# Bucket counts of an edge sort: a VectorE sum in place of TensorE identity products

**Profile.** The page is one execution under the profiler, slowest core; times in us unless marked ns, Lnnn a source line. Parts: engine busy times, 40 slices in busy tenths (PEclk is TensorE's granted clock), DMA queues, the critical chain, the costliest instruction groups (busy, mean ns, idle before and its releaser), DMA issues. The chain is left out here.

```text
span 4585.2 us, 80295 instructions
## 1 busy us (share of the span) xinstructions
PE 3536.3 (77%) x23736; PEld 3254.9 (71%) x23736; DVE 2391.9 (52%) x6078; ACT 968.8 (21%) x3630; POOL 2648.1 (58%) x2391
## 2 busy tenths in 40 slices
PE   1888888888888888789996666666666666667766
PEld 1887888888878888789996566666666666666665
DVE  3666666666666666577776234434343434343343
ACT  0333333333333333322221011111111111111111
POOL 1555555555555555411023777777777777777775
PEclk9777777777777777799998778788778887887787
DMA  8111121212111111188885333333333333333332
GB/s 288 71 75 75 73 77 72 78 71 77 72 75 75 75 75 75 75 293 283 282 283 168 103 111 106 110 106 111 106 110 107 111 106 110 106 111 106 108 109 82
DMA packets 209634, 539.56 MB, mean 118 GB/s; under 512 B 46204, under 2 KB 99708, under 8 KB 197053
## 3 DMA queue, kind: packets, MB, share of 16 engines
q1 hardware_dynamic: 62063, 254.46, 16.4%
q0 software_dynamic: 91328, 237.87, 16.0%
q10 hardware_dynamic: 56206, 46.80, 3.2%
HBM read 370.48 MB, written 168.47 MB: 118 GB/s over the span
## 5 line engine op out<-in xcount | busy, mean ns | idle before, releaser
L1277 POOL DMA_INDIRECT r_rows<-x_rows,r_index x1664 | 1570.9, 944 | 527.4 <-issue 483.8
L1295 PE MATMUL r_ps_sum<-r_hot,r_rows 128*128 128x128 f32 x3328 | 607.9, 339 | 664.6 <-DMA r_rows<-x_rows,r_index 664.0
L1295 PEld LDWEIGHTS r_ps_sum<-r_hot,r_rows 128*128 128x128 f32 x3328 | 518.6, 237 | 741.8 <-DMA r_rows<-x_rows,r_index 740.6
L716 POOL DMA_INDIRECT lines<-a_rows,a_target x476 | 524.7, 1102 | 623.9 <-ACT a_rows L859 552.8
L789 PE MATMUL a_ps_rows<-a_window,a_at_hot 128*128 128x128 f32 x3808 | 708.5, 349 | 82.7 <-DVE a_at_hot L958 79.1
L789 PEld LDWEIGHTS a_ps_rows<-a_window,a_at_hot 128*128 128x128 f32 x3808 | 648.3, 255 | 120.3 <-issue 113.1
L859 ACT ACTIVATE a_rows<-a_ps_rows,a_weight 128x128 f32<-128x128 f32 x1904 | 531.3, 371 | 697.7 <-PE a_ps_rows L789 697.7
L1375 DVE TENSOR_TENSOR ut<-ut,r_ps_sum 128x128 f32 x208 | 60.1, 289 | 1108.2 <-PE r_ps_sum L1295 1108.2
L1292 PE MATMUL r_ps_sum<-r_hot,r_attr 128*128 128x128 f32 x3328 | 592.9, 337 | 23.9 <-DVE r_hot L1359 22.8
L667 POOL TENSOR_TENSOR a_picked<-a_hot,a_own_rank 128x1372 f32<-128x1372 bf16 x119 | 447.9, 3764 | 241.9 <-DVE a_hot L915 235.9
L1292 PEld LDWEIGHTS r_ps_sum<-r_hot,r_attr 128*128 128x128 f32 x3328 | 551.5, 250 | 35.9 <-DVE r_hot L1359 23.8
(11 more groups left out here) (163 smaller groups left out, 3614.4 us busy)
## 6 DMA issues: line engine op xcount, KB each, us to landing
b_part<-lines SPq DMA_DIRECT2D x98, 1320.0 KB, 6.0
r_attr<-edge_attr_dram SPq DMA_DIRECT2D x207, 512.0 KB, 3.5
r_rows<-x_rows,r_index POOLq DMA_INDIRECT x1664
lines<-empty_line ACTq DMA_DIRECT2D x6, 4224.0 KB, 32.6
a_window<-x_dram SPq DMA_DIRECT2D x119, 64.0 KB, 1.8
lines<-a_rows,a_target POOLq DMA_INDIRECT x476, 2.8
b_xin<-x_dram ACTq DMA_DIRECT2D x97, 64.0 KB, 3.2
x_rows<-x_sb ACTq DMA_DIRECT2D x97, 64.0 KB
```

Source lines behind the costliest of these rows:

```text
L716: pool.indirect_dma_start(lines, bass.IndirectOffsetOnAxis(target[:, q, g:g + 1], 0), rows[:, q, g, :], None)\
L1277: pool.indirect_dma_start(rows[:, q, t, :], None, x1_rows, bass.IndirectOffsetOnAxis(index[:, q, t:t + 1], 0)).then_inc(rows_gathered[q], 16)
L1295: done = pe.matmul(ps_sum[u][:, 0:WIN], rows[:, 2 * u + h, t, :], hot[:, 2 * u + h, t, :], start=False, stop=h == 1 and t == HALF - 1)
```

**Old kernel.**

- time, median of 3: 4583.91 us (4583.86 to 4593.34)
- profiled execution, its own time: 4587.28 us
- span in the profile: 4585.2 us
- PE busy: 3536.3 us (77%)
- DVE busy: 2391.9 us (52%)
- POOL busy: 2648.1 us (58%)
- ACT busy: 968.8 us (21%)
- 1000 to 1200 us: PE, DVE, POOL, ACT busy: 178.72, 123.89, 106.08, 67.41 us
- 1000 to 1200 us: granted clock of PE: 0.78

**Computes.**

```python
def gnn0(x, row, col, vals, W, b):            # row = src, col = dst
    ax = segment_sum(vals[:, None] * x[col], row, num_segments=12500)
    return ax @ W + b

def gnn1(h, e_ij, src, dst, W1, b1, W2, b2, gamma, beta):
    u = segment_sum(h[src], dst, 12500) + segment_sum(e_ij, dst, 12500)
    out = relu(u @ W1 + b1) @ W2 + b2 + h
    return layernorm(out) * gamma + beta

x = layernorm(x + gnn0(x, src, dst, edge_weight, W, b))
x = layernorm(x + gnn1(x, edge_attr, src, dst, ...))
```

**Modification.** The 14 products of `hot` with the identity, accumulated in PSUM, are dropped from PE. DVE sums `hot` over its last axis (the 14 edges of a partition) into a new SBUF tile `summed`, in f32, and ACT reads its bf16 copy from there. In the loop, the sum for set n+2 stands on DVE between the second and the third node comparison (`heat`) of set n; the products stood on PE between the last `spread` and the third `fetch`.

```diff
+        summed = sb("a_summed", [P, B])
...
-            def count(m, u):
-                pe.wait_ge(hot_ready, m + 1)
-                for t in range(TILES):
-                    done = pe.matmul(ps_count[:, 0:B], ident[:], hot[:, u, :, t], start=t == 0, stop=t == TILES - 1)
-                done.then_inc(counts_summed, 1)
...
                 spread(n, q % 2, 3)
-                if has(n + 2):
-                    count(n + 2, q % 2)
                 fetch(n, q, 2, turn)
...
             def keep_counts(m):
                 act.wait_ge(counts_summed, m + 1)
-                act.activation(counts[:], ps_count[:, 0:B], ACT.Copy).then_inc(counts_ready, 1)
+                act.activation(counts[:], summed[:], ACT.Copy).then_inc(counts_ready, 1)
...
+            def counts_of(m, u):
+                dve.wait_ge(hot_ready, m + 1)
+                if not isinstance(m, int) or m > 0:
+                    dve.wait_ge(counts_ready, m)
+                dve.reduce_sum(summed[:], hot[:, u], AX.X).then_inc(counts_summed, 1)
...
                 heat(n, 0)
                 heat(n, 1)
+                if has(n + 2):
+                    counts_of(n + 2, q % 2)
                 if later:
                     targets_of(n + 1, (q + 1) % TURNS, turn + (q + 1) // TURNS)
                 heat(n, 2)
```

More of the change, by code:

```diff
@@ L813, in _ @@
             pe.wait_ge(made, 12)
-            count(0, 0)
             ranks(0)
             starts_of(0)
-            count(1, 1)
             lines_of(0)
@@ L982, in _ @@
             buckets_of(0, 0)
+            counts_of(0, 0)
             dve.wait_ge(made, 11)
@@ L992, in _ @@
             buckets_of(1, 1)
+            counts_of(1, 1)
             ranks_of(0)
```

**Estimate beforehand.** The prediction took the sort to be bound by a ring of waits between PE and DVE, no engine full. 1.70 us less about 0.45 us is 1.25 us per set; x 119 = 149 us; 4584 - 149 = 4435 us, range 4375 to 4530.

**Effect.** The kernel now needs 4.4% less time.

The kernel after takes 4385.69 us, median of four runs (4383.85 to 4386.35); the kernel before took 4584.69 us beside it. The ratio is 0.9561, 95% interval 0.9545 to 0.9578: 199 us less. All of it lies in the sort. The stage behind it issues its first load at 1947.3 us before and at 1746.0 us after, 201.3 us earlier, and the two later stages take what they took (2637.9 us from there to the end of the span before, 2638.3 us after).

What follows compares the result with a forecast made beforehand.

Steps and rivals of the forecast that it cites:

- The main cause: Sorting loop: 14 count products, 2.65 us on PE, delay the bucket totals; DVE's 1.70 us wait per set mostly goes.
- the ring: Sorting loop, 119 sets of some 15.3 us: PE and DVE hand work to each other, no engine full.
- The price on VectorE: New DVE reduction, 1.55 us, in the 1.94 us gap before the third comparison: costs nothing or a few tenths.
- The term that was mis-sized: DVE's wait for bucket totals after the fourth comparison: 1.70 us saved less about 0.45 us, 1.25 us per set.
- nothing given back: Case where the whole 1.70 us per set in the sort is gained: 202 us, giving 4382 us.
- The rival of the clock: TensorE's clock stays low all set; fetches and placing products stretch about 2.5 us, about 4680 us; slower in all 0.10.
- The smaller loss: New reduction slows GpSimd's multiplication running beside it in the sort; no size given; slower in all 0.10.

**Why the prediction was right.**

**The main cause.** It is the one that the prediction named. The 14 count products held TensorE's queue for 2.65 us between the last spread and the third fetch. The bucket totals stand behind them in that queue, and VectorE, which closes the ring of the sort, waited for the totals 1.68 us a set on average (1.33 and 2.01 us by turns). Without the products it waits 0.27 us. With the products put back and their sum read by nothing, the kernel took 0.9997 of the time of before (0.9987 to 1.0007): all 199 us were theirs, and none was the handover's over ScalarE. That their place ahead of the totals matters, and not their mere amount, is read from the timelines, where TensorE has no idle time from the first fetch to the totals, 7.59 us before and 6.18 us after; no run moved all 14 to another place.

**The price on VectorE.** The prediction put the new reduction at 1.55 us, by the elements of another reduction, and held it to be nearly free in VectorE's 1.94 us wait for TensorE. It takes 1.571 us and shows no cost: the first comparison and the place reduction behind the third lie 4.08 us apart before and after. This is a matter of place. With the reduction moved ahead of the first comparison the kernel took 4547.9 us, some 160 us more than after, though VectorE is busy only 59% of the span.

The Trainium skill (VectorE: DVE Perf Modes, section "The perf-mode tier table") gives `tensor_reduce` no faster mode for bf16. The traces agree: 1571 ns for 1372 bf16 elements is 1.15 ns each, 1777 ns for 1568 f32 elements is 1.13 ns each.

**The term that was mis-sized.** The prediction took VectorE's wait for the totals, 1.70 us per set, as the gain and gave back 0.45 us, for what would be left of a wait and for an overrun of the reduction: 1.25 us, 149 us in all, 4435 us. Of the wait 0.27 us is left, no overrun shows, and the stretch from the totals to the next set's first comparison got 0.29 us shorter, which the sum didn't have: 1.41 + 0.29 = 1.70 us a set, times 119 is 202 us, beside 199 us measured. The prediction's figure with nothing given back, 4382 us, is 4 us from the measured time by luck: two errors cancel, and the step from a turn of 15.36 us to one of 13.65 us, at both of which the ring runs in step with TensorE's clock (last section), happens to be as long as the old wait.

**The rival of the clock.** The prediction feared that without the dense products TensorE's clock would stay low for the whole set, and gave that 4680 us. It came in part, and the sum that led to 4435 us had nothing for it. The third fetch takes 1.81 us on average, at a granted clock of 0.52 in its first 1.5 us, where it took 1.07 us, and the second 2.02 us instead of 1.78 us: some 1 us of the 2.65 us is paid back there. The prediction let the third fetch start 2.4 us earlier in the set, but it starts 1.80 us earlier, by the timelines of one set: 5.41 us after the first comparison of node numbers instead of 7.21 us. The clock is high again, though, in the placing products and behind them, and there the eight passes of `lines_of`, short products behind the placing ones, take 0.97 us in every set instead of 1.36 us on average. The mean granted clock from 1000 to 1200 us went from 0.78 to 0.75, and the time fell all the same. What is left of the wait, 0.27 us, stands behind this slow third fetch: with ScalarE's copy of the counts, the other thing ahead of the totals, moved out of the way, the time stayed at 4385.27 us.

**GpSimd.** The smaller loss that the prediction named, a slower multiplication on GpSimd beside the new reduction, didn't come: the multiplication beside the reduction takes 3.76 us before and after.

**What fell.** The picture that each product ahead of the totals costs its own time is too simple. Four unread products put at the old place were expected to cost 90 us; the kernel took 4393.04 us, a ratio to before of 0.9569 against 0.9561 without them, with intervals that overlap. They delay the third fetch by 0.72 us, and the fetch, now at full clock, gives it back: the turn stays at 13.65 us.

**What to carry to other kernels.**

Read what a change is worth from the wait that it ends, not from the busy time that it moves: here 2.65 us of TensorE work per set were worth 1.70 us, and 1.57 us put on VectorE showed no cost where it stood idle and cost 1.37 us where it didn't. When work leaves an in-order queue, ask what stood behind it and who waits for that; and put the replacement into a wait that another engine sets. Work taken from TensorE can come back as a lower clock in the work that is left, so read the durations of the products that stay. And look whether the granted clock comes round once per turn of the loop: then a small change can vanish, as 0.7 us of products did here.

**What was not expected of the hardware.**

The turn of the ring doesn't follow TensorE's work smoothly. The mean turn over some 80 sets is 13.65 us, equal to within 0.001 us, in four kernels (after; four products more at one place; at another; ScalarE's copy moved), though up to 0.9 us of products come on top, and 15.36 us in the kernel before and in the one with the 14 unread products.

The granted clock goes along with this. Stretches cut where it changes: length, busy times, granted clock (the third figure from the end), first after, then before:

```profile
1003.40:1010.23 6.83, 5.96 (x31) 5.84 (x32) 6.30 (x10) 2.46 (x9) 4.77 (x2) 0.50 0.04 14
1010.23:1017.06 6.83, 5.74 (x51) 5.32 (x50) 4.78 (x14) 2.67 (x11) 3.42 (x3) 1.00 0.41 154
1017.06:1023.88 6.82, 6.04 (x31) 5.92 (x32) 6.29 (x9) 2.46 (x9) 4.76 (x2) 0.50 0.06 24
1023.88:1030.71 6.83, 5.64 (x51) 5.24 (x50) 4.65 (x14) 2.63 (x11) 3.41 (x3) 1.00 0.38 144
```

```profile
1000.66:1007.49 6.83, 5.88 (x47) 5.18 (x46) 4.24 (x11) 2.59 (x11) 2.87 (x3) 1.00 0.28 107
1007.49:1014.32 6.83, 6.33 (x38) 6.00 (x36) 3.09 (x6) 1.30 (x6) 4.28 (x2) 0.50 0.16 61
1014.32:1024.56 10.24, 9.29 (x78) 8.26 (x78) 7.03 (x17) 4.12 (x17) 4.41 (x4) 1.00 0.29 111
1024.56:1031.38 6.82, 5.95 (x35) 5.33 (x33) 4.81 (x9) 2.29 (x8) 4.78 (x2) 0.50 0.00 1
```

After, the clock is low (1.2 GHz) for 6.83 us and full (2.4 GHz) for 6.83 us. Together that is 13.65 us, one turn, and from 400 to 1500 us its rises all lie 13.65 us apart. Before, it comes round in 30.72 us, which is two turns of 15.36 us. That is why the eight passes of `lines_of` met the low clock in every other set:

```profile
1008.07 1.75 PE L756 MATMUL a_ps_start<-ones,a_steps 99*128 99x1 f32 x8
...
1023.40 0.97 PE L756 MATMUL a_ps_start<-ones,a_steps 99*128 99x1 f32 x8
```

In the kernel with four products at the old place the clock has the same 13.65 us, but stands otherwise to the set: it rises as the third fetch starts, and it falls earlier, so that the eight products of the first two spreads take 0.90 us there and 0.61 us after. So ring and clock run in step in these kernels. No run was made to test which of them holds the other; the same turn under unequal work speaks for the clock.

The Trainium skill (TensorE: Matmul & The Clock Gate, section "What's actually happening") says that the window by which the chip sets the clock runs freely and doesn't begin anew with a kernel. The equal turns and the evenly spaced rises agree with a ring that has fallen into step with it; no run here shows that a kernel can't shift it.
